# A new flat order of a fused attention and feed-forward kernel, and twelve matmuls on zeros at its start

### What is the reference?

```python
# x: (32, 112, 256), ctx: (32, 375, 256), all float32; 16 heads of depth 16; FF = 1024; 8 experts, top 2
x = x + tanh(g_xattn) * attention(layernorm(x), ctx, ctx, wq, bq, wk, bk, wv, bv, wo, bo)
t = layernorm(x).reshape(-1, 256)
probs = softmax(t @ router_w)
top = top_k(probs, 2); top = top / sum(top)
y = gelu(t @ w1 + b1) @ w2 + b2                  # one feed-forward net, scaled per token
x = x + tanh(g_ffn) * y * sum(combine)           # combine: the two weights put at their experts
# attention: q = ln @ wq + bq, k = ctx @ wk + bk, v = ctx @ wv + bv, softmax(q k^T / 4) v, then @ wo + bo
```

### Which lines change?

The words of PROGRAM are put in another order throughout (the same words, apart from `qm`, which is now written `qm.0`). A word `zw` sets the high part of XT to zero on VectorE, and twelve words `wm` multiply those zeros by themselves (128x128 by 128x512, fp32r) into the second T bank, which nothing else uses at that time. The words of the first stage and of the end are shown of the list, and all of the other code.

```diff
@@ -50,140 +50,140 @@
 
 
 PROGRAM = words("""
-   ld.1 zi zy ld.0 zq ld.2 ld.3 ld.5 zr lw.0 zh wq ld.4 ld.7 ld.6 lw.1
-   cl@1 qs@0 zp l1@0 xn@0 wk xl@2 kd.1@0 cx xt@0 w.0 wv k.0@0 q.0@0 ql@0 l1@1 q.1@0 k.1@0 cl@2 v.0@0
-   ct@1 qa xn@1 ka.0@0 xt@1 w.1 v.1@0 qm wl v.2@0 q.0@1 l1@2 xl@3 qs@1 q.1@1 kd.0@1 s.0@0 kd.1@1 on.0 s.1@0 tg zv zo
-   v.0@1 s.2@0 xn@2 v.1@1 s.3@0 s.4@0 k.0@1 bv k.1@1 tl@0 lw.2 xt@2 bw bo s.5@0 cl@3 s.6@0 v.2@1 kd.1@2 s.7@0 s.8@0
-   s.9@0 s.10@0 q.0@2 s.11@0 s.12@0 k.0@2 ct@2 s.13@0 on.1 k.1@2 ct@3 s.14@0 s.15@0 v.0@2 s.0@1 v.1@2 s.1@1 mt@0 s.2@1
-   s.3@1 s.4@1 v.2@2 s.5@1 m@0 s.6@1 s.7@1 st.0@0 s.8@1 st.1@0 s.9@1 kd.0@2 st.2@0 s.10@1 st.3@0 s.11@1 xb@0 w.2 l1@3
...
-   au@31 lo.2@12 tl@13 up.1@12 n1@31 up.2@12 rw.2@12 n2@31 m@30 up.3@12 m@31 wo@27 lo.3@12 up.4@12 x2n@13 up.5@12
-   up.6@12 up.7@12 rw.3@12 rw.4@12 x2t@13 rw.5@12 lo.4@12 lo.5@12 dh.0@12 rw.6@12 rw.7@12 rt@13 up.0@13 rw.8@12
-   dn.0@12 ru@13 ol@11 ol@12 dh.1@12 lo.6@12 lo.7@12 dn.1@12 rx@13 lo.0@13 rw.0@13 rw.1@13 up.1@13 ol@13 rw.2@13
-   rw.3@13 up.2@13 lo.1@13 up.3@13 up.4@13 lo.2@13 up.5@13 up.6@13 lo.3@13 lo.4@13 up.7@13 rw.4@13 dh.0@13 rw.5@13
-   lo.5@13 lo.6@13 rw.6@13 rw.7@13 lo.7@13 rw.8@13 dn.0@13 dh.1@13 dn.1@13
+   ld.1 ld.0 ld.2 ld.3 zy zq zi ld.5 lw.0 zw wm@0 ld.7 ld.4 wm@1 wm@2 wm@3 wm@4 wm@5 wm@6 zp zr wm@7 zh zo lw.1 cl@1
+   wm@8 wm@9 l1@0 wk wm@10 ld.6 xl@2 xn@0 qs@0 cx kd.1@0 wm@11 ql@0 wq wl cl@2 w.0 xt@0 k.0@0 q.0@0 wv l1@1 q.1@0
+   k.1@0 qa v.0@0 xn@1 ka.0@0 ct@1 l1@2 qs@1 xt@1 on.0 qm.0 v.1@0 v.2@0 zv w.1 xn@2 tg q.0@1 q.1@1 s.0@0 s.1@0 kd.0@1
+   v.0@1 s.2@0 v.1@1 k.0@1 s.3@0 s.4@0 bv xt@2 k.1@1 bw bo s.5@0 kd.1@1 s.6@0 ct@2 v.2@1 s.7@0 lw.2 s.8@0 s.9@0 s.10@0
+   s.11@0 q.0@2 s.12@0 s.13@0 k.0@2 cl@3 k.1@2 s.14@0 tl@0 s.15@0 on.1 xl@3 v.0@2 s.0@1 s.1@1 mt@0 ct@3 s.2@1 wr v.1@2
+   kd.1@2 m@0 s.3@1 s.4@1 v.2@2 s.5@1 s.6@1 s.7@1 st.0@0 s.8@1 st.1@0 s.9@1 st.2@0 s.10@1 l1@3 q.1@2 kd.0@2 s.11@1
...
+   rw.1@12 lo.2@12 au@31 pv.0@31 pv.1@31 pv.2@31 pv.3@31 up.1@12 n1@31 up.2@12 rw.2@12 n2@31 rw.3@12 up.3@12 m@31
+   rw.4@12 wo@27 lo.3@12 rw.5@12 up.4@12 ol@11 up.5@12 x2n@13 up.6@12 rw.6@12 up.7@12 x2t@13 dh.0@12 rw.7@12 lo.4@12
+   rw.8@12 rt@13 up.0@13 dn.0@12 ol@12 ru@13 lo.5@12 rw.0@13 dh.1@12 dn.1@12 lo.6@12 lo.7@12 ol@13 rx@13 lo.0@13
+   up.1@13 lo.1@13 up.2@13 rw.1@13 lo.2@13 lo.3@13 up.3@13 rw.2@13 rw.3@13 lo.4@13 lo.5@13 up.4@13 rw.4@13 up.5@13
+   rw.5@13 rw.6@13 lo.6@13 lo.7@13 up.6@13 up.7@13 dh.0@13 rw.7@13 rw.8@13 dn.0@13 dh.1@13 dn.1@13
""")
@@ -356,6 +356,7 @@
         ct_hi_done = sem("ct_hi_done")
         ct_lo_done = sem("ct_lo_done")
         pads_zeroed = sem("pads_zeroed")
+        blank_done = sem("blank_done")
         qs_low_zeroed = sem("qs_low_zeroed")
         qs_high_zeroed = sem("qs_high_zeroed")
         qs_next_zeroed = sem("qs_next_zeroed")
@@ -805,6 +806,8 @@
             for word in PROGRAM:
                 op, i, n = word
                 bank = P_BANK[BANKS.get(word, 0)]
+                if op == "zw":
+                    dve.memset(XT[0][:, :, :].bitcast(F32), 0.0).then_inc(blank_done, 1)
                 if op == "zp":
                     for part in CT:
                         dve.memset(part[:, :, :, SK:SKP].bitcast(F32), 0.0).then_inc(pads_zeroed, 1)
@@ -1018,6 +1021,12 @@
             for word in PROGRAM:
                 op, i, n = word
                 p = BANKS.get(word, 0)
+                if op == "wm":
+
+                    if n == 0:
+                        pe.wait_ge(blank_done, 1)
+                    pe.matmul(T_BANK[1][:, 0:DC * GTOK], XT[0][:, 0, 0:128], XT[0][:, :, :].rearrange("p c n -> p (c n)"),
+                              start=True, stop=True)
                 if op == "mt":
 
                     take("TR", mlo_done, n + 1)
```

More of the change, by code:

```diff
@@ L113 @@
-   ql@8 s.0@16 dn.0@4 st.11@14 s.1@16 x2t@5 s.2@16 k.0@18 s.3@16 k.1@18 s.4@16 st.0@15 pv.2@14 rt@5 pv.3@14 s.5@16
-   kd.0@17 ct@19 up.0@5 s.6@16 lo.0@5 xn@9 up.1@5 lo.1@5 s.7@16 ru@5 s.8@16 st.1@15 dh.1@4 st.2@15 s.9@16 v.2@17
-   s.10@16 au@14 st.3@15 s.11@16 st.4@15 rx@5 v.0@18 st.5@15 s.12@16 st.6@15 s.13@16 rw.0@5 dn.1@4 s.14@16 n1@14
-   st.7@15 st.8@15 xb@6 s.15@16 v.1@18 l1@10 k.0@19 rw.1@5 st.9@15 s.0@17 st.10@15 s.1@17 k.1@19 st.11@15 rw.2@5
-   pv.0@15 s.2@17 s.3@17 up.2@5 mt@16 up.3@5 kd.1@17 s.4@17 s.5@17 up.4@5 n2@14 up.5@5 s.6@17 s.7@17 up.6@5 up.7@5
@@ L153 @@
-   st.6@24 kd.1@27 x2n@9 rw.7@8 rw.8@8 dh.0@8 dn.0@8 s.10@25 k.0@28 st.7@24 st.8@24 n2@23 s.11@25 v.1@27 s.12@25
-   st.9@24 k.1@28 st.10@24 s.13@25 x2t@9 l1@14 dh.1@8 ql@13 s.14@25 s.15@25 dn.1@8 up.0@9 s.0@26 s.1@26 lo.0@9 mt@25
-   up.1@9 lo.1@9 xn@14 up.2@9 lo.2@9 pv.0@24 rt@9 pv.1@24 cl@29 s.2@26 s.3@26 ru@9 st.11@24 lo.3@9 v.2@27 s.4@26
-   st.0@25 s.5@26 up.3@9 up.4@9 st.1@25 st.2@25 s.6@26 s.7@26 rx@9 pv.2@24 pv.3@24 s.8@26 s.9@26 m@25 v.0@28 xb@10
-   st.3@25 ct@29 s.10@26 rw.0@9 s.11@26 rw.1@9 au@24 st.4@25 st.5@25 s.12@26 rw.2@9 v.1@28 s.13@26 kd.1@28 up.5@9
@@ new lines @@
+   st.3@0 on.2 ql@1 st.4@0 s.12@1 k.0@3 st.5@0 cl@4 s.13@1 k.1@3 s.14@1 st.6@0 kd.1@3 st.7@0 s.15@1 pv.0@0 pv.1@0
+   s.0@2 mt@1 ct@4 s.1@2 st.8@0 st.9@0 s.2@2 v.0@3 s.3@2 st.10@0 w.2 s.4@2 v.1@3 st.11@0 ct@5 s.5@2 s.6@2 pv.2@0
+   pv.3@0 m@1 s.7@2 s.8@2 st.0@1 st.1@1 v.2@3 s.9@2 s.10@2 v.0@4 kd.0@3 st.2@1 au@0 st.3@1 s.11@2 s.12@2 k.0@4 s.13@2
+   s.14@2 k.1@4 n1@0 st.4@1 pv.0@1 s.15@2 st.5@1 st.6@1 s.0@3 v.1@4 cl@5 mt@2 st.7@1 qs@2 s.1@3 st.8@1 ct@6 s.2@3
+   st.9@1 on.3 s.3@3 n2@0 st.10@1 s.4@3 st.11@1 au@1 kd.0@4 s.5@3 pv.1@1 pv.2@1 pv.3@1 s.6@3 s.7@3 cl@6 xn@3 st.0@2
@@ new lines @@
+   v.2@4 w.3 s.8@3 st.1@2 s.9@3 k.0@5 st.2@2 s.10@3 st.3@2 k.1@5 st.4@2 m@2 v.0@5 st.5@2 s.11@3 n1@1 st.6@2 s.12@3
+   st.7@2 s.13@3 v.1@5 xb@0 st.8@2 s.14@3 n2@1 lw.3 s.15@3 v.2@5 s.0@4 mt@3 s.1@4 pv.0@2 pv.1@2 s.2@4 st.9@2 s.3@4
+   st.10@2 pv.2@2 s.4@4 kd.1@4 s.5@4 wo@0 w.4 s.6@4 ql@2 tl@1 xt@3 kd.1@5 st.11@2 s.7@4 k.0@6 st.0@3 k.1@6 st.1@3
+   s.8@4 lw.4 st.2@3 s.9@4 q.0@3 ct@7 pv.3@2 cl@7 au@2 kd.0@5 s.10@4 st.3@3 w.5 m@3 s.11@4 st.4@3 n1@2 s.12@4 st.5@3
+   v.0@6 xl@4 lw.5 st.6@3 s.13@4 n2@2 st.7@3 s.14@4 kd.0@6 kd.1@6 st.8@3 s.15@4 wo@1 lw.6 mt@4 st.9@3 s.0@5 q.1@3
@@ new lines @@
+   x2n@0 v.1@6 w.6 s.1@5 st.10@3 st.11@3 s.2@5 k.0@7 x2t@0 k.1@7 st.0@4 s.3@5 st.1@4 pv.0@3 pv.1@3 pv.2@3 rt@0 pv.3@3
+   s.4@5 m@4 w.7 st.2@4 cl@8 s.5@5 st.3@4 v.2@6 s.6@5 up.0@0 s.7@5 up.1@0 s.8@5 ru@0 v.0@7 lo.0@0 s.9@5 st.4@4 rw.0@0
+   lo.1@0 rx@0 v.1@7 s.10@5 lw.7 qs@3 up.2@0 s.11@5 up.3@0 s.12@5 au@3 rw.1@0 up.4@0 s.13@5 st.5@4 s.14@5 kd.1@7 n1@3
+   st.6@4 s.15@5 ct@8 xb@1 l1@4 k.0@8 rw.2@0 s.0@6 lo.2@0 n2@3 lo.3@0 rw.3@0 s.1@6 rw.4@0 kd.0@7 st.7@4 st.8@4 k.1@8
+   st.9@4 rw.5@0 pv.0@4 s.2@6 mt@5 st.10@4 lo.4@0 rw.6@0 st.11@4 s.3@6 wo@2 up.5@0 xn@4 s.4@6 s.5@6 up.6@0 dh.0@0 ql@3
@@ new lines @@
+   rw.7@0 s.6@6 st.0@5 s.7@6 up.7@0 rw.8@0 st.1@5 s.8@6 au@4 s.9@6 pv.1@4 pv.2@4 pv.3@4 s.10@6 lo.5@0 s.11@6 v.2@7
+   st.2@5 s.12@6 xt@4 dn.0@0 s.13@6 st.3@5 s.14@6 st.4@5 m@5 pv.0@5 s.15@6 n1@4 st.5@5 lo.6@0 kd.1@8 q.0@4 st.6@5
+   s.0@7 mt@6 st.7@5 q.1@4 st.8@5 s.1@7 dh.1@0 s.2@7 st.9@5 st.10@5 dn.1@0 xl@5 cl@9 st.11@5 s.3@7 n2@4 s.4@7 v.0@8
+   st.0@6 s.5@7 lo.7@0 ct@9 s.6@7 st.1@6 wo@3 m@6 st.2@6 s.7@7 kd.0@8 x2n@1 v.1@8 s.8@7 k.0@9 st.3@6 st.4@6 l1@5 qs@4
+   cl@10 au@5 pv.1@5 pv.2@5 pv.3@5 s.9@7 st.5@6 k.1@9 s.10@7 st.6@6 s.11@7 st.7@6 v.2@8 ct@10 x2t@1 st.8@6 st.9@6
@@ new lines @@
+   s.12@7 s.13@7 v.0@9 st.10@6 v.1@9 st.11@6 s.14@7 ql@4 n1@5 k.0@10 ol@0 k.1@10 pv.0@6 pv.1@6 pv.2@6 rt@1 pv.3@6
+   s.15@7 kd.0@9 up.0@1 xn@5 lo.0@1 s.0@8 lo.1@1 mt@7 kd.1@9 up.1@1 cl@11 kd.1@10 m@7 s.1@8 up.2@1 up.3@1 lo.2@1 ru@1
+   au@6 up.4@1 s.2@8 rx@1 s.3@8 v.2@9 lo.3@1 st.0@7 n2@5 s.4@8 v.0@10 st.1@7 s.5@8 st.2@7 s.6@8 up.5@1 s.7@8 n1@6
+   s.8@8 up.6@1 s.9@8 up.7@1 s.10@8 s.11@8 rw.0@1 wo@4 st.3@7 s.12@8 st.4@7 s.13@8 rw.1@1 k.0@11 st.5@7 st.6@7 s.14@8
+   tl@2 n2@6 s.15@8 k.1@11 tl@3 st.7@7 s.0@9 st.8@7 mt@8 kd.0@10 s.1@9 wo@5 st.9@7 st.10@7 ct@11 cl@12 s.2@9 m@8
@@ new lines @@
+   v.1@10 kd.1@11 rw.2@1 st.11@7 xt@5 v.2@10 s.3@9 xl@6 lo.4@1 s.4@9 kd.0@11 pv.0@7 pv.1@7 pv.2@7 pv.3@7 xb@2 lo.5@1
+   rw.3@1 s.5@9 au@7 rw.4@1 s.6@9 st.0@8 lo.6@1 v.0@11 xb@3 ct@12 lo.7@1 q.0@5 s.7@9 st.1@8 cl@13 s.8@9 st.2@8 q.1@5
+   st.3@8 rw.5@1 n1@7 x2n@2 s.9@9 st.4@8 s.10@9 st.5@8 k.0@12 n2@7 rw.6@1 v.1@11 s.11@9 st.6@8 qs@5 x2t@2 wo@6 st.7@8
+   s.12@9 lo.0@2 st.8@8 s.13@9 ql@5 rt@2 up.0@2 up.1@2 st.9@8 lo.1@2 kd.0@12 s.14@9 rw.7@1 s.15@9 ru@2 up.2@2 rw.8@1
+   dh.0@1 dn.0@1 rx@2 s.0@10 rw.0@2 s.1@10 rw.1@2 k.1@12 st.10@8 s.2@10 rw.2@2 dh.1@1 l1@6 mt@9 s.3@10 dn.1@1 rw.3@2
@@ new lines @@
+   st.11@8 s.4@10 rw.4@2 up.3@2 pv.0@8 pv.1@8 pv.2@8 pv.3@8 s.5@10 s.6@10 up.4@2 up.5@2 xn@6 au@8 m@9 lo.2@2 s.7@10
+   s.8@10 up.6@2 up.7@2 lo.3@2 s.9@10 n1@8 v.2@11 s.10@10 st.0@9 lo.4@2 st.1@9 s.11@10 lo.5@2 v.0@12 kd.1@12 st.2@9
+   s.12@10 s.13@10 xt@6 st.3@9 cl@14 st.4@9 v.1@12 s.14@10 s.15@10 st.5@9 ct@13 q.0@6 s.0@11 st.6@9 mt@10 s.1@11
```

(22 more changed lines are left out.)

132 lines of the change are left out of this document (68 added, 64 removed).

### Where does the old version spend its time?

The page is one execution under the profiler, slowest core; times in us unless marked ns, Lnnn a source line. Parts: engine busy times, 40 slices in busy tenths (PEclk is TensorE's granted clock), DMA queues, the critical chain, the costliest instruction groups (busy, mean ns, idle before and its releaser), DMA issues.

```text
span 698.0 us, 20139 instructions
## 1 busy us (share of the span) xinstructions
PE 669.5 (96%) x7448; PEld 626.7 (90%) x7448; DVE 504.5 (72%) x1281; ACT 449.1 (64%) x851; POOL 270.8 (39%) x376
## 2 busy tenths in 40 slices
...
GB/s 171 204 188 201 187 171 190 65 144 164 78 125 82 170 82 105 131 134 155 98 121 118 152 94 133 146 104 185 71 143 97 130 130 83 86 111 3 17 3 31
DMA packets 51856, 83.81 MB, mean 120 GB/s; under 512 B 11568, under 2 KB 34864, under 8 KB 51760
## 3 DMA queue, kind: packets, MB, share of 16 engines
...
## 4 chain that ended last, share of the span: by engine, by line
PE 84%; SPq 3%; DMA 3%; issue 3%; DVE 3%; ACT 2%; POOL 1%; ACTq 0%; POOLq 0%; DVEq 0%
PE P L1014 41%; PE S L1040 13%; PE T L1052 11%; PE OT L1070 10%; PE P L1103 3%; PE TR L1079 2%; SPq L478 1%; PE TR L1156 1%; PE P L1173 1%; DMA QS<-q_parts 1%; PE TR L1141 1%; SPq L483 1%; PE TR L1085 1%; SPq L489 1%; DVE NEGM L851 1%
## 5 line engine op out<-in xcount | busy, mean ns | idle before, releaser
L851 DVE TENSOR_REDUCE NEGM<-S 112x1 f32<-112x375 f32 x512 | 264.2, 539 | 51.9 <-PE S L1040 49.5
L761 ACT ACTIVATE PROBS<-T 125x448 f32<-125x448 f32 x384 | 196.6, 543 | 91.1 <-PE T L1052 80.7
L1040 PE MATMUL S<-KS,QS 96*112 96x376 f32 x512 | 170.6, 359 | 7.9 <-DMA QS<-q_parts 4.5
L1052 PE MATMUL T<-QS,KS 98*125 98x224 f32 x768 | 144.9, 282 | 1.2 <-ACT PROBS L761 0.6
L1052 PEld LDWEIGHTS T<-QS,KS 98*125 98x125 f32 x768 | 122.5, 187 | 6.9 <-ACT PROBS L761 3.6
L1040 PEld LDWEIGHTS S<-KS,QS 96*112 96x112 f32 x512 | 86.0, 177 | 21.7 <-issue 12.3
L670 POOL CAST HT_HI<-HG 128x256 fp32r<-128x256 f32 x108 | 43.6, 404 | 148.4 <-ACT HG L792 100.7
L1070 PE MATMUL OT<-PROBS,VA 125*17 125x112 f32 x3072 | 85.5, 260 | 0.0
L672 POOL TENSOR_TENSOR HT_LO<-HG,HT_HI 128x256 fp32r<-128x256 f32 x108 | 80.2, 743 | 8.7
L1070 PEld LDWEIGHTS OT<-PROBS,VA 125*17 125x17 f32 x3072 | 71.0, 97 | 10.6 <-issue 5.5
L792 ACT ACTIVATE HG<-P,B 128x256 f32<-128x256 f32 x112 | 52.1, 475 | 30.2 <-PE P L1014 26.2
...
## 6 DMA issues: line engine op xcount, KB each, us to landing
...
KS<-KLO SPq DMA_DIRECT2D x128, 94.0 KB, 2.4
...
```

Of the source, the lines that this page charges most:

```text
L761: act.activation(PT[0:KN, k, pp * 4 * SQ:(pp + 1) * 4 * SQ], T_BANK[i % 2][0:KN, 0:4 * SQ], ACT.Exp, scale=SCALE).then_inc(exp_done, 1)
L851: dve.tensor_reduce(NEGM[:, n % 2, col:col + 1], S_BANK[i % 2][0:SQ, 0:SK], AX.X, ALU.max, negate=True).then_inc(max_done, 1)
L1040: pe.matmul(S_BANK[i % 2][0:SQ, 0:SKP], QS[0:96, n // GB % 2, i % 2, i // 2, j * SQ:(j + 1) * SQ], KS[0:96, n % RING, i // 2, :], start=Tr ...
L1052: mm = pe.matmul(T_BANK[i % 2][0:KN, r * 2 * SQ:(r + 1) * 2 * SQ], KS[0:98, n % RING, pair, k * KN:(k + 1) * KN], QS[0:98, n // GB % 2, :, ...
```

### What were the times without the change?

| | before |
|---|---|
| time, median of 3 runs | 704.11 us |
| the profiled execution: its own time | 699.78 us |
| the profiled execution: span | 698.0 us |
| TensorE matmul busy (PE) | 669.5 us, 96% |
| TensorE weight load busy (PEld) | 626.7 us, 90% |
| VectorE busy (DVE) | 504.5 us, 72% |
| ScalarE busy (ACT) | 449.1 us, 64% |
| GpSimd busy (POOL) | 270.8 us, 39% |
| PE's share of the chain that ended last | 84% |
| granted TensorE clock, mean | 0.995 of full |

### Did it help?

The kernel needs nearly the same time, 0.49% more.

The kernel after took 706.51 us (median of 20 runs, 703.36 to 711.08), the kernel before 702.91 us in the same rounds (20 runs, 700.42 to 704.60). The ratio is 1.0049 with a 95% interval of 1.0034 to 1.0064: slower by 3.6 us. The profiled execution has a span of 702.9 us against 698.0.

The account below looks back on a forecast made before the run. TensorE was taken to bound the kernel, with full windows from 100 to 550 us. From 704.11 us, gains of 0.5, 0.5, 0.3 and 0.5 us gave 702.3 us, range 698.8 to 706.2.

Parts of the forecast that it names:

- The middle: 100 to 550 us, where TensorE's windows are full: a new order only moves overlaps; 0.5 us gain allowed, 2 us doubt either way.
- The start: Up to the first scores: 0.5 us gain from the raised clock and another 0.5 us from small loads moved ahead.
- the zeros: Zero matmuls before the first transposes fill the 8.2 us wait, take nothing from it and raise the clock: 0.5 us gain.
- small loads: At the start, 16 small loads go ahead of the third context, keeping its bytes away from the query load: 0.5 us gain.
- The end: Last groups in nearly the same order; one routing step moves behind the last split: about 0.3 us gain.
- The way to the other side: Third context late, third key projection slips 1 to 2 us, middle adds VectorE waits: 706.5 us; chance of slower 0.16.

### Why was the prediction wrong?

It forecast 702.3 us, within 698.8 to 706.2. The kernel after took 706.51 us against 702.91, ratio 1.0049 (1.0034 to 1.0064).

The main cause: the new order of the middle makes TensorE wait for DMA transfers that land too late for it. PE's idle time between 100 and 600 us rose from 1.31 to 6.13 us, and the largest gaps (0.92 us at 166, 0.92 at 367, 1.41 at 495) lead back to a key move, a context load and a query load. With the new order put in the first 87 us alone the kernel took 703.20 us; in the rest alone, 708.91. With the loads of the context and of x cut to one partition, every instruction and every order kept, the new order took 702.74 us, ratio to the kernel before 0.9995 (0.9970 to 1.0021), and the old 701.68, ratio 0.9994 (0.9976 to 1.0012): most of the loss went with the bytes, though the intervals leave some 2 us of difference open. The Trainium skill says, in DMA: Bandwidth & Descriptors, section Issuing engines are not separate DMA queues, that transfers issued by different engines run on the same 16 DMA engines and interleave. The runs bear on the interleaving alone, since the transfers compared here all left one queue, and there they agree: at 161.3 us the two kernels issue the same key move of 94 KB, and it landed in 3.9 us where a context load was issued right behind it and in 2.2 us where nothing followed for 2 us; with that context load cut to one partition the move took 3.2 us, and PE's wait behind it went from 0.92 to 0.23. At 495 us two things came together: with a store and an x load put in front, the query load started 1.65 us behind the key move instead of 0.27, and its last part took 4.4 us to land instead of 3.4. With the thin loads the late start stayed (1.91 us) and the last part landed in 2.9 us; the wait was gone.

What speaks against a simple repair: the new order with the whole old issue order took 710.95 us, with three places of the queue changed 709.42, with two 707.38. In each, single waits went and others came.

Point by point:

- The middle (a gain of 0.5 us, with 2 us of doubt): this is the step that failed. It was argued that TensorE is busy all through 100 to 550 us, so that a new order could only move overlaps. That a stretch has no wait is a property of the order, and of the moments at which its loads are issued, not of the stretch. It was the thing that could be lost, and 4.8 us of it were. The SP queue's part of the new order stood in the new list and was priced for the start only.
- The start (two gains of 0.5 us by the first scores, one from the zeros, one from small loads put ahead of the third context): the first scores came 0.6 us sooner, 27.39 against 28.01 us. By the profiled executions all of it is from the zeros: without them the new order's first scores start at 28.23. The six matmuls of the first key projection took 1.05 us instead of 2.20 (some 1.2 had been forecast). The order takes a part back, since the work on x that the projection waits behind starts at 8.83 instead of 7.37: the projection ended at 11.33 us, against 11.43. The small loads did what was said to the query load, which took 5.23 us instead of 6.28, and 4.95 without the zeros; but it was issued at 22.03 instead of 21.60, and at 23.14 without the zeros. The kernel after was 0.7 us ahead still at 102 us, in the profiled execution, but nothing of the start was seen in the time: the new start with the old rest took 703.20 us, ratio 1.0013 (0.9993 to 1.0032). So a silent step failed too, that a lead at 28 us is still there at 700. In the old order with the zeros the scores came 1.2 us sooner and the time was 703.25, ratio 1.0020 (1.0000 to 1.0040), with a new wait of 1.18 us for a key move at 59 us.
- The zeros themselves do not cost. The new order took 707.94 us without them (ratio 1.0091, 1.0066 to 1.0115) and 706.51 with them (1.0049, 1.0034 to 1.0064).
- The end (0.3 us): hardly anything. PE's idle time from 600 us to the end is 6.99 us after and 7.38 before; from the last output projection (668.26 us before, 673.17 after) to the end both kernels need 29.7 us.
- The way to the other side was given 706.5 us and 0.16; the time was that by luck, since the mechanism was another. The third context did not come late: PE's wait of 0.51 us ahead of the third key projection at 40.46 us is gone in the kernel after. VectorE was 72% busy in both.

What stays open: how much of the remaining 1.1 us between the two kernels with thin loads is compute order and how much the transfers that were left. Also, why the key move of 161 us still took 3.2 us to land, against 2.2, when only a thin load followed it. And why an order repaired in the two places that cost most made as much loss elsewhere: with these two waits gone it still took 707.38 us, ratio 1.0063 (1.0043 to 1.0083).
